# Gather indices through a second tile: one load a visit, and a VectorE copy of each half

**Trace summary.** One profiled execution on the slowest core, in us unless ns is written; L12 is line 12 of the kernel. 1 busy time (PEld: TensorE's weight loads), 2 busy tenths in 40 slices (PEclk: granted clock), 3 DMA queues, 4 the chain that ended last, 5 costly groups with the idle time before them and its releaser, 6 DMA issues. The chain is left out here.

```text
span 3577.1 us, 49546 instructions
## 1 busy us (share of the span) xinstructions
PE 2620.7 (73%) x12159; PEld 2154.4 (60%) x12159; DVE 2172.3 (61%) x6206; ACT 1958.3 (55%) x4098; POOL 1699.1 (47%) x1791
## 2 busy tenths in 40 slices
PE   6597776777776777777776777777677777777776
PEld 5254665666665656656565666666566665666655
DVE  3574665666565666656566565656666666666657
ACT  4464555555555555555555555555555555555554
POOL 1762544454454545444454544445454554544533
PEclk9798888888888888888887888888887888888888
DMA  6685655665665656656565656656565665666644
GB/s 196 149 251 181 186 174 177 175 190 177 180 182 171 186 174 188 182 174 180 179 186 171 187 176 183 178 176 185 173 185 173 189 188 170 186 178 182 185 137 144
DMA packets 314376, 642.57 MB, mean 180 GB/s; under 512 B 77068, under 2 KB 134784, under 8 KB 314344
## 3 DMA queue, kind: packets, MB, share of 16 engines
q0 software_dynamic: 130624, 425.12, 41.1%
q1 hardware_dynamic: 182728, 214.31, 19.3%
q10 hardware_dynamic: 992, 2.79, 0.2%
HBM read 583.38 MB, written 58.64 MB: 179 GB/s over the span
## 5 line engine op out<-in xcount | busy, mean ns | idle before, releaser
L951 POOL DMA_INDIRECT e_kv<-kv_tab,e_idx x1568 | 1524.2, 972 | 1618.0 <-DMA e_idx<-src_tiles_dram 1189.7
L1000 PE MATMUL e_gate_ps<-wd_hi_lo,high 128*128 128x512 f32 x1572 | 842.9, 536 | 760.5 <-DVE e_gated L1140 754.3
L1068 ACT ACTIVATE e_gate_ps<-e_gate_ps 128x1024 f32<-128x1024 f32 x786 | 793.2, 1009 | 1026.8 <-DMA q_tab<-l_q_out 495.4
L1150 DVE CUSTOM_DVE_ANT_0 e_gated<-e_gated,e_q_ps 128x256 f32<-128x256 f32 x1576 | 595.2, 413 | 1198.2 <-remote 1010.7
L1140 DVE TENSOR_TENSOR e_gated<-e_kv,e_gate_ps 128x1024 f32<-128x1024 f32 x788 | 956.5, 1214 | 25.0 <-issue 11.5
L988 PE MATMUL e_sum_ps<-e_gated,weighed_hot 128*128 128x256 f32 x3168 | 889.9, 407 | 18.8 <-issue 16.6
L1000 PEld LDWEIGHTS e_gate_ps<-wd_hi_lo,high 128*128 128x128 f32 x1572 | 350.2, 223 | 851.1 <-DVE e_gated L1140 785.1
L1001 PE MATMUL e_gate_ps<-wd_bias,low 128*128 128x512 f32 x1572 | 709.3, 451 | 0.0
L988 PEld LDWEIGHTS e_sum_ps<-e_gated,weighed_hot 128*128 128x128 f32 x3168 | 632.0, 211 | 111.5 <-issue 17.6
L1084 ACT ACTIVATE weighed_hot<-hot,e_attn 128x128 f32<-128x128 bf16 x1580 | 516.7, 401 | 58.6 <-DVE e_attn L1160 58.6
L1019 PE MATMUL e_q_ps<-q_win,hot_t 128*128 128x256 f32 x1572 | 514.9, 345 | 1.6 <-issue 1.6
(11 more groups left out here) (162 smaller groups left out, 1501.0 us busy)
## 6 DMA issues: line engine op xcount, KB each, us to landing
e_attr<-attr_groups_dram SPq DMA_DIRECT2D x784, 128.0 KB
e_kv<-kv_tab,e_idx POOLq DMA_INDIRECT x1568
e_q_next<-q_tab SPq DMA_DIRECT2D x98, 256.0 KB
sum_tab<-e_sums SPq DMA_DIRECT2D x100, 128.0 KB
e_prior<-sum_tab SPq DMA_DIRECT2D x99, 128.0 KB
kv_tab<-l_kv_out SPq DMA_DIRECT2D x49, 256.0 KB
q_tab<-l_q_out SPq DMA_DIRECT2D x49, 256.0 KB
xt_tab<-xt_out SPq DMA_DIRECT2D x49, 132.0 KB, 1.7
```

Of the source, the lines that this page charges most:

```text
L951: pool.indirect_dma_start(kv[:, k, :], None, kv_tab, bass.IndirectOffsetOnAxis(ap=idx[:, k:k + 1], axis=0)).then_inc(kv_landed[k // G][k % ...
L1000: nc.tensor.matmul(gate_ps[:, k, :], high[:, s % 2, cols], wd_hi_lo[:], start=True, stop=False)
L1068: nc.scalar.activation(gate_ps[:, 2 * p:2 * p + 2, :], gate_ps[:, 2 * p:2 * p + 2, :], ACT.Silu).then_inc(silu_ready[s][p], 1)
L1150: last = nc.vector.tensor_tensor_reduce(rows, rows, q_ps[:, k, :], 1.0, 0.0, ALU.mult, ALU.add, dot[:, s * G + k:s * G + k + 1])
```

**Old kernel.**

- time, median of 3 runs (lowest to highest): 3571.84 us (3556.04 to 3574.24)
- the profiled execution: its time, its span: 3578.99 us, 3577.1 us
- busy share of TensorE, VectorE, ScalarE, GpSimd: 73%, 61%, 55%, 47%
- granted TensorE clock, mean: 0.829
- DMA queue of the gathers, share of 16 engines: 41.1%
- DMA queue of the other loads and stores: 19.3%

**Reference program.**

```python
q_i = q[dst]
k_j = k[src]
v_j = v[src]
attn = jnp.sum(q_i * k_j * dk, axis=1)
attn = jax.nn.silu(attn) * _cosine_cutoff(edge_weight)
msg = v_j * dv * attn[:, None]
agg = jax.ops.segment_sum(msg, dst, num_segments=x.shape[0])
```

**Modification.** A second index tile `idx_next` takes the 16 columns of a visit in one load. VectorE copies a half of it into `idx` right behind the product that frees this half: the second half at c = 1, the first half of the next visit at c = 3. The gathers wait for the copy. In SyncE's order the one load stands at the head of a visit, where two loads stood between the attribute loads and in front of the load of `prior`.

```diff
@@ -828,6 +828,7 @@
 
         attr = sb("attr", [P, GROUPS, SPAN], F32)
         idx = sb("idx", [P, BLOCK_TILES], I32)
+        idx_next = sb("idx_next", [P, BLOCK_TILES], I32)
         kv = sb("kv", [P, BLOCK_TILES, 2 * H], F32)
         q_next = sb("q_next", [P, 2 * H], F32)
         place = sb("place", [P, BLOCK_TILES], BF16)
@@ -844,7 +845,8 @@
         hot_ps = psum("hot_ps", [P, 2 * G, P], BF16)
         sum_ps = psum("sum_ps", [P, 2 * H], F32)
 
-        attr_landed, idx_landed, q_landed = sems("attr_landed", GROUPS), sems("idx_landed", 2), sem("q_landed")
+        attr_landed, idx_landed, q_landed = sems("attr_landed", GROUPS), sem("idx_landed"), sem("q_landed")
+        idx_ready = sems("idx_ready", 2)
         q_ready = sem("q_ready")
         kv_landed = [sems(f"kv_landed{i}_", 2) for i in range(GROUPS)]
         stored, prior_landed, all_stored = sem("stored"), sem("prior_landed"), sem("all_stored")
@@ -896,11 +898,11 @@
                     sp.dma_start(attr[0:R, c, :], part).then_inc(attr_landed[c], 16)
                     sp.dma_start(attr[R:P, c, :], part).then_inc(attr_landed[c], 16)
 
-                def load_idx(half, t):
+                def load_idx(part):
+
                     sp.wait_ge(go, 1)
-                    sp.wait_ge(gated_ready[2 * half + 1][1], visit.prev)
-                    sp.dma_start(idx[:, half * HALF:(half + 1) * HALF],
-                                 src_tiles[:, bass.ds(t * BLOCK_TILES + half * HALF, HALF)]).then_inc(idx_landed[half], 16)
+                    sp.wait_ge(idx_ready[1], visit.prev)
+                    sp.dma_start(idx_next[:], src_tiles[:, part]).then_inc(idx_landed, 16)
 
                 def rows_of(register):
                     row = nc.s_assert_within(sp.snap(register), 0, NP - P,
@@ -922,20 +924,20 @@
                     n = visits(sp, t)
                     node = sp.value_load(walk[0:1, 1, bass.ds(t, 1)], min_val=0, max_val=N - 1)
                     with sp.Fori(0, n) as r:
+                        load_idx(bass.ds(t * BLOCK_TILES, BLOCK_TILES))
                         load_attr(0, t)
                         load_attr(1, t)
-                        load_idx(0, t)
                         load_attr(2, t)
                         load_attr(3, t)
                         sp.wait_ge(go, 1)
                         sp.wait_ge(q_ready, visit.prev)
                         sp.dma_start(q_next[:], q_tab[bass.ds(window_row(sp, node, r), P), :]).then_inc(q_landed, 16)
                         store_sums(visit.prev2, row_before2)
-                        load_idx(1, t)
                         load_prior(row_before)
                         sp.reg_mov(row_before2, row_before)
                         sp.reg_mov(row_before, window_row(sp, node, r))
                         visit.step()
+                load_idx(slice(0, BLOCK_TILES))
                 store_sums(visit.prev2, row_before2)
                 load_prior(row_before)
                 store_sums(visit.prev, row_before)
@@ -944,7 +946,7 @@
 
             @block.gpsimd
             def _(pool):
-                visit = Visits(pool, "pool_e", "now16")
+                visit = Visits(pool, "pool_e", "cur prev")
                 pool.sem_inc(go, 1)
 
                 def gather(k):
@@ -953,7 +955,7 @@
 
                 def gather_half(half):
                     pool.wait_ge(go, 1)
-                    pool.wait_ge(idx_landed[half], visit.now16)
+                    pool.wait_ge(idx_ready[half], visit.cur if half else visit.prev)
                     for k in range(half * HALF, (half + 1) * HALF):
                         gather(k)
 
@@ -1116,7 +1118,7 @@
             @block.vector
             def _(dve):
                 nc.vector.memset(kv[:, 3 * G:BLOCK_TILES, :], 0.0).then_inc(rest_zero, 1)
-                visit = Visits(dve, "dve_e", "cur prev now16 now32 late32")
+                visit = Visits(dve, "dve_e", "cur prev now16 next16 now32 late32")
                 preset(dve, low_ready, 0)
                 preset(dve, hot_ready, 0)
                 preset(dve, attn_ready, 3)
@@ -1125,6 +1127,8 @@
                     preset(dve, [s[p] for s in dotted], 2)
                 dve.sem_inc(place_ready, 2)
                 dve.sem_inc(cut_ready, 2)
+                dve.sem_inc(idx_ready[0], 1)
+                dve.sem_inc(idx_ready[1], 2)
 
                 nc.vector.memset(sums[:], 0.0).then_inc(sums_ready, 1)
                 for t in (dot, silu_dot, attn, cut_now):
@@ -1151,6 +1155,11 @@
                                                               ALU.mult, ALU.add, dot[:, s * G + k:s * G + k + 1])
                     last.then_inc(dotted[s][p], 1)
 
+                def take_idx(half):
+
+                    part = slice(half * HALF, (half + 1) * HALF)
+                    nc.vector.tensor_copy(idx[:, part], idx_next[:, part]).then_inc(idx_ready[half], 1)
+
                 def attend(c):
                     s = slot(c, 3)
                     cols = slice(s * G, (s + 1) * G)
@@ -1182,6 +1191,9 @@
                 dve.wait_ge(dve_ready, 1)
                 dve.wait_ge(pool_ready, 1)
                 dve.wait_ge(act_ready, 1)
+                dve.wait_ge(go, 1)
+                dve.wait_ge(idx_landed, visit.now16)
+                take_idx(0)
                 gate_rows(0, 0)
                 with dve.Fori(0, BLOCKS) as t:
                     n = visits(dve, t)
@@ -1200,6 +1212,12 @@
                                 one_hot(c)
                                 dot_rows(c, 0)
                             gate_rows(c, 1)
+                            if c == 1:
+                                take_idx(1)
+                            if c == GROUPS - 1:
+                                dve.wait_ge(go, 1)
+                                dve.wait_ge(idx_landed, visit.next16)
+                                take_idx(0)
                             attend(c)
                             low_attr(c)
                             if c == GROUPS - 1:
```

**Predicted.** The prediction took a half-visit loop of gathers, VectorE's wait, freeing product and index load as the bound: 196 x 2.0 = 392 us saved gives 3180 us, with some taken off for collisions 3215 us, range 3130 to 3540 us.

**After the run.** The kernel now needs 5.2% more time.

The changed kernel took 3758.78 us (median of 10 runs, 3719.32 to 3784.85), the kernel before 3569.98 us (10 runs): a ratio of 1.052, 95% interval 1.0482 to 1.0558. The change made it slower by 189 us. The profiled execution of the changed kernel, 3797.08 us, is one of its slow runs, 1% above the median; what follows is read from its half visits, which a faster execution of the same kernel (3689.20 us, among the experiments) shows alike.

A forecast was written before the change was run, and what follows sets the result against it.

The forecast's parts named there:

- half a visit is a loop: Edge stage: gathers, VectorE's wait, freeing product, index load and gathers again bound half of a visit of about 32.2 us.
- the wait hangs on the gathers: VectorE's 5.2 us wait for "remote" ends when eight gathers are over or nearly over; if not, time stays near 3570 us.
- a copy and a semaphore take 0.6 us: Between freeing product and gathers: copy at most 0.39 us plus semaphore 0.2 us replace the 2.6 us load, saving 2.0 us per half.
- VectorE's wait of 5.2 us is more than the 2.0 us: In each half visit, VectorE's wait exceeds the 2.0 us saved, so no other work becomes the limit.
- gathers colliding with the attribute loads: In the edge stage, collisions take back part of the saving, moving the forecast from 3180 to 3215 us.
- The way named as the strongest to a slower kernel: VectorE's copy waits for an index load held in the in-order queue: 1 us a visit, 3670 us; slower given 0.10.

**Why the prediction was wrong.**

The forecast was 3215 us (3130 to 3540), faster; the changed kernel took 3758.78 us, slower by 189 us. The main cause of the loss: while GpSimd works through a run of eight gathers, most of the semaphore updates by which TensorE tells the other engines that a product is done reach them late, the last ones when the run is over, a median of 11.98 us after its first gather (11.84 us before the change). This is called the hold here. The change starts the run 1.8 us sooner behind the product that frees the indices (0.83 instead of 2.65 us), so the hold falls on an earlier group of edge tiles: the silu (ScalarE) that VectorE's next-to-last gating product of a half visit needs started over 2 us behind its TensorE product in 99% of the half visits, in 1% before the change. So 4.65 us of work instead of 1.83 us are left when the hold ends. Per half visit (from one run of gathers to the next, 196 in all) that is 1.8 us saved, 2.8 us lost and 0.1 us of hold more: 17.47 us instead of 16.30 us. With the copies alone moved 1.7 us later, everything else of the change kept, the loss was gone (1.0011 of the kernel before); with four of the eight gathers of a run left out the hold ended at 6.07 us and half a visit fell to 11.64 us.

- That half a visit is a loop of gathers, a wait, the freeing product, the index supply and gathers again: right. Where the hold became 5.8 us shorter, with four gathers to a run, half a visit became 5.7 us shorter; and the mean half visit grew by 1.13 us, times 196 that is 222 us, where the span grew by 218 us.
- That the wait hangs on the gathers, put as an inference: right. But who waits for what was not seen: ScalarE and VectorE wait for TensorE's updates of products that had long ended. The label "remote", and a DMA of an earlier stage named as releaser, hid that; TensorE's rows beside the waits would have shown it, as the product of 1813.93 did not release the silu until 1816.98 in the kernel before.
- That a copy and a semaphore take 0.6 us where the load took 2.6 us: nearly right in sum, 0.83 for 2.65, and not in its terms. The copy takes 0.17 us, not up to 0.39, and from its end to the first gather it is 0.75 us, where an estimate of 0.2 us stood.
- The step that failed: "VectorE's wait of 5.2 us is more than the 2.0 us, so no other work need come forward as the limit." It took the work between the end of the wait and the freeing product for a constant 2 us. That work is what the hold leaves undone, and it depends on how far the pipeline has come when the gathers start. In the kernel before, the 2.65 us of index load let TensorE signal the first of the last two pairs ahead of the hold (its product ended 3.15 us after the first gather), and the second pair's silu got its signal within the run, so only a scalar product and the freeing product remained. In the changed kernel that first product ended 4.41 us after the first gather, its silu was caught, and behind the hold came that silu, the weighing, a cast, a second silu and two gating products, 4.65 us. The idle time that the load left GpSimd was not free to take away; in it TensorE's updates came without delay.
- That gathers colliding with the attribute loads give back some 35 us: not what happened. One attribute load let go earlier, alone in the kernel before, made it 1.1% faster, and with the new order of the loads kept and only the copies moved later there was no loss.
- The way named as the strongest to a slower kernel, VectorE held up by a late index load, was not the one: no wait of VectorE ahead of the copy is among the waits of the changed kernel.

What stays open: which path TensorE's updates and GpSimd's gather instructions share, whether other work of GpSimd would hold the updates too, and why the kernel with gathers of 2 rows instead of 128 has more left after the hold in 35 of 194 half visits (some 8 us), which makes it slower than the changed one.

**What to carry to other kernels.**

Before a wait is shortened, ask what the other engines get done in it: a faster start of one engine is worth only what the rest of the loop keeps of it, so re-derive the work that follows the wait instead of taking it from the old trace. Where an engine starts late and the releaser named is "remote" or absurd, set the end of the producing instruction beside the start of the consumer; here a gap of microseconds was a late signal, and what counted was not how long the product took but whether it ended ahead of the hold. In a kernel that gathers by GpSimd and computes on TensorE, try runs of gathers placed where nobody needs TensorE's signals, or shorter runs (the run of four here left half of the gathers out; the same gathers in shorter runs were not tried).

**What the runs showed of the hardware.**

- TensorE's semaphore updates come late during a run of gathers by GpSimd. For products that ended 5 to 6 us after the first gather the median delay was 6.33 us in the changed kernel, for those that ended 12 us or more after it 0.01 us. ScalarE's and VectorE's updates had a median delay of 0.01 us throughout. The hold is not closed: of the late updates with a record, 15% in the changed kernel and 35% in the kernel before came earlier than 11 us after the first gather, one at a time.
- The length of the hold follows the number of gather instructions, not the bytes: 11.78 us with 2 rows a gather (3.3% of the DMA engines' time) and 11.98 us with 128 rows (37.2%), but 6.07 us with four gathers. From four to eight gathers it grows by about 1.5 us a gather, more than the 1.25 us from one gather's row to the next.
- When the hold ends, the updates come in order, 0.05 to 0.06 us apart (1812.81 to 1813.10 for six). The Trainium skill, "TensorE: Matmul & The Clock Gate", section "The cost: per-tile semaphore tail", says that where the MATMUL of every tile (of an array packed with several) increments a semaphore, the increments serialize, and its model of the tail has 26.3 ns for each. The trace agrees that they come one by one, but here, without packing, at about twice that distance.
